# A graph network's last layer: matmuls of a tile in the same TensorE step as its transposes

### What does this kernel compute?

```python
def _L1_gnn_ref(x, src, dst, theta_w, theta_b, phi_w, phi_b):
    x_src = x[src]
    x_dst = x[dst]
    theta_x = (x_dst - x_src) @ theta_w.T + theta_b
    phi_x = x_src @ phi_w.T + phi_b
    e = jax.nn.relu(theta_x + phi_x)
    out = jax.ops.segment_max(e, dst, num_segments=x.shape[0])
    return jnp.where(jnp.isfinite(out), out, 0.0)
...
x = _layernorm(x + _L0_gnn_ref(...), axis=-1)
x = _layernorm(x + _L1_gnn_ref(x, src, dst, ...), axis=-1)
```

### What does the change do?

On TensorE and ScalarE the lags of three stages fall by one, and TensorE's order becomes: transposes of tile c, best rows of tile c - 1, matmuls of tile c. The counter of normalized rows counts sub-tiles in place of tiles. In the steps that are unrolled, at the start and at the end, each scatter waits for its own sub-tile; in the loop the four wait for the whole tile, as before. VectorE's stages and their lags stay, but for the counter.

```diff
@@ -494,9 +494,13 @@
 
             def scatter_tails(t):
                 s = t.slot(2)
-                pool.wait_ge(l1["rows"], t.n + 1)
-                pool.nop(nofuse=True)
+                if t.k is not None:
+                    pool.wait_ge(l1["rows"], 4 * t.n + 4)
+                    pool.nop(nofuse=True)
                 for g in range(SUB):
+                    if t.k is None:
+                        pool.wait_ge(l1["rows"], 4 * t.n + g + 1)
+                        pool.nop(nofuse=True)
                     pool.indirect_dma_start(
                         out=out, out_offset=bass.IndirectOffsetOnAxis(
                             ap=tail_i[:, t.slot(4), g:g + 1].bitcast(U32), axis=0),
@@ -833,7 +837,7 @@
                                               agg[:, s, c, g * P:(g + 1) * P], ident[:, :])
                     mm.then_inc(M["best_bank"], 1)
 
-            pipeline(pe, NT, 4, [(2, best_rows), (0, edge_rows), (1, edge_mlp)])
+            pipeline(pe, NT, 4, [(0, edge_rows), (1, best_rows), (0, edge_mlp)])
 
 
         @block.scalar
@@ -997,7 +1001,7 @@
                 for g in range(SUB):
                     mm = act.activation(sq[:, s, g, :], d_rows[:, s, g, :], ACT.Identity,
                                         scale=inv[:, s, 0, g:g + 1], bias=neg[:, s, 0, g:g + 1])
-                mm.then_inc(M["rows"], 1)
+                    mm.then_inc(M["rows"], 1)
 
             def copies(t):
                 s = t.slot(2)
@@ -1017,7 +1021,7 @@
                     act.wait_ge(M["best"], 2 * t.n + o + 1)
                     act.activation(agg[:, s, o, :], zt[:, s, o, :], ACT.Relu, bias=cols[:, 4, o:o + 1]).then_inc(M["e"], 1)
 
-            pipeline(act, NT, 4, [(0, copies), (2, best_norm), (1, relu_e)])
+            pipeline(act, NT, 4, [(0, copies), (1, best_norm), (0, relu_e)])
 
 
         @block.vector
@@ -1376,7 +1380,7 @@
 
             def last_rows(t):
                 s = t.slot(2)
-                wait(dve, M["rows"], t.n - 1)
+                wait(dve, M["rows"], 4 * (t.n - 1))
                 for j in range(2):
                     dve.wait_ge(M["best_bank"], 2 * t.n + j + 1)
                     dve.tensor_tensor(d_rows[:, s, 2 * j:2 * j + 2, :],
```

### Where does the old version spend its time?

The page is one execution under the profiler, slowest core; times in us unless marked ns, Lnnn a source line. Parts: engine busy times, 40 slices in busy tenths (PEclk is TensorE's granted clock), DMA queues, the critical chain, the costliest instruction groups (busy, mean ns, idle before and its releaser), DMA issues.

```text
span 2280.5 us, 34017 instructions
## 1 busy us (share of the span) xinstructions
PE 1867.5 (82%) x8275; PEld 1181.5 (52%) x8275; DVE 1568.4 (69%) x4955; ACT 1062.2 (47%) x2235; POOL 1406.9 (62%) x1422
## 2 busy tenths in 40 slices
PE   4899999969999999687878787738788777877874
PEld 3688888856666666433333333325445444554442
DVE  9977777758999999778888888814444444444443
ACT  4133333313343434267777777734444434444442
POOL 6044444454444544377777777647777777777773
PEclk7999999989999999899999999968888888888887
DMA  3011111136666666279999999942333333333331
GB/s 85 15 68 65 65 65 65 65 119 171 177 189 173 187 174 217 67 260 334 342 341 339 337 342 339 318 114 73 85 89 90 93 97 97 96 98 99 99 99 46
DMA packets 242255, 353.15 MB, mean 155 GB/s; under 512 B 109491, under 2 KB 167599, under 8 KB 242086
## 3 DMA queue, kind: packets, MB, share of 16 engines
q1 hardware_dynamic: 149686, 183.15, 25.5%
q0 software_dynamic: 65856, 141.45, 19.5%
q10 hardware_dynamic: 26672, 28.09, 3.7%
HBM read 210.72 MB, written 180.47 MB: 172 GB/s over the span
## 4 chain that ended last, share of the span: by engine, by line
PE 23%; issue 20%; DVE 19%; POOL 17%; DMA 14%; ACT 5%; DVEq 1%; POOLq 1%; SPq 0%; ACTq 0%
POOL gathered_all L491 6%; PE bank L650 5%; POOL layer_all L528 4%; DMA layer_all<-d_sorted,node_i 4%; DMA gathered_all<-in_x_dram,ends_i 4%; POOL out_dram L500 4%; PE bank L817 3%; PE bank L819 3%; POOL node_x_all L491 3%; DVE layer_all L1249 3%; DMA out_dram<-node_x_all 3%; DMA node_x_all<-x_tab,ends_i 2%; PE bank L798 2%; PE bank L579 2%; PE bank L804 2%
## 5 line engine op out<-in xcount | busy, mean ns | idle before, releaser
L528 POOL DMA_INDIRECT layer_all<-d_sorted,node_i x392 | 391.4, 998 | 125.2 <-issue 109.3
L483 POOL DMA_INDIRECT sorted<-pay_t,place_i x196 | 192.9, 984 | 250.2 <-issue 191.9
L491 POOL DMA_INDIRECT gathered_all<-in_x_dram,ends_i x196 | 207.7, 1060 | 216.0 <-DVE ends_i L1185 161.8
L780 PE MATMUL bank<-layer_all,ident 128*128 128x512 f32 x392 | 198.7, 631 | 101.1 <-DVE layer_all L1325 101.0
L1410 DVE TENSOR_TENSOR_SCAN layer_all<-same_row,layer_all,bank 128x512 f32<-128x512 f32 x96 | 122.9, 1280 | 212.8 <-PE bank L819 212.8
L977 ACT ACTIVATE node_x_all<-bank,neg,inv 128x256 f32<-128x256 f32 x392 | 224.5, 573 | 56.6 <-DVE neg L1356 55.8
L500 POOL DMA_INDIRECT out_dram<-layer_all,tail_i x196 | 195.6, 998 | 79.1 <-issue 57.0
L491 POOL DMA_INDIRECT gathered_all<-x_tab,ends_i x196 | 188.4, 961 | 89.2 <-issue 60.1
L979 ACT ACTIVATE layer_all<-bank,neg,inv 128x256 f32<-128x256 f32 x392 | 225.8, 576 | 0.0
L491 POOL DMA_INDIRECT node_x_all<-x_tab,ends_i x196 | 185.2, 945 | 59.7 <-issue 58.2
L817 PE MATMUL bank<-h_xt,w_dst 128*128 128x512 f32 x392 | 217.1, 637 | 0.0
(11 more groups left out here) (188 smaller groups left out, 3753.0 us busy)
## 6 DMA issues: line engine op xcount, KB each, us to landing
node_x_all<-in_x_dram SPq DMA_DIRECT2D x97, 512.0 KB
x_tab<-layer_all SPq DMA_DIRECT2D x97, 512.0 KB, 3.7
out_dram<-node_x_all SPq DMA_DIRECT2D x97, 512.0 KB, 4.9
edge<-sorted SPq DMA_DIRECT2D x49, 520.0 KB, 4.3
d_sorted<-layer_all ACTq DMA_DIRECT2D x49, 512.0 KB, 3.3
layer_all<-d_sorted,node_i POOLq DMA_INDIRECT x392
sorted<-pay_t,place_i POOLq DMA_INDIRECT x196, 2.4
gathered_all<-in_x_dram,ends_i POOLq DMA_INDIRECT x196
```

Source lines behind the costliest of these rows:

```text
L483: pool.indirect_dma_start(out=table, out_offset=bass.IndirectOffsetOnAxis(ap=place_i[:, s, g:g + 1].bitcast(U32), axis=0), in_=pay_t[:, s, ...
L491: pool.indirect_dma_start(out=to[:, g, :], out_offset=None, in_=table, in_offset=bass.IndirectOffsetOnAxis(ap=idx[g], axis=0)).then_inc(do ...
L528: pool.indirect_dma_start(out=node_d[0:rows, s, j, :], out_offset=None, in_=d_sorted, in_offset=bass.IndirectOffsetOnAxis(ap=node_i[0:rows ...
L780: pe.matmul(z[i], ident[0:rows, 0:rows], node_d[0:rows, s, 2 * i:2 * i + 2, :].rearrange("p a d -> p (a d)"), start=False, stop=True).then ...
```

### How fast was the old version?

| what | before |
|---|---|
| time, median of 3 runs | 2282.22 us (2279.6 to 2284.67) |
| the profiled execution: its time, its span | 2282.21 us, 2280.5 us |
| busy share of the span: TensorE, VectorE, ScalarE, GpSimd | 82%, 69%, 47%, 62% |
| first gathers of tile 3 of the last layer | at 1532.53 us |
| GpSimd busy from 2100 to 2230 us | 98.82 of 130 us |
| TensorE busy from 2100 to 2230 us | 100.83 of 130 us, clock 0.88 |
| last scatter | 2268.96 us, for 0.98 us |

### What was predicted before the run?

The prediction took GpSimd's back-to-back gathers and scatters to bound the last layer, so steady gain 0; start 5, end 8.2 and 1.5 us sum to 14.7 us of 2282.2, about 2267 us, range 2261 to 2273 us.

### What happened to the run time?

Change in run time: -0.74%.

The changed kernel took 2264.36 us (median of 4 runs, 2262.5 to 2267.05); beside it the kernel before took 2281.77 us (4 runs). The ratio is 0.9926, with a 95% interval of 0.9914 to 0.9939: 17.4 us less.

The account below looks back on a forecast made before the run.

Parts of the forecast that it names:

- The direction and the two places: Whole kernel: faster, chance 0.89, with gains only at the last layer's start (5 us) and end (8.2 and 1.5 us).
- GpSimd bounds the steady part: Last layer's steady part: two gathers and the scatter with their gaps fill 600.9 of 600 us, 15.3 us a step.
- TensorE's shorter wait: Last layer's steady part: TensorE waits less on maximum and ReLU, but GpSimd's transfers stay as they were; gain 0.
- The forecast way to a slower kernel: Steady part: TensorE's serial step at a lower clock outgrows GpSimd's by 0.5 us, costing 22 us, near 2290 us; slower 0.05.
- The start's 5 us: Layer's start: GpSimd's 5.55 us gap ahead of tile 3's gathers shrinks to 0.30 us as its end indices come earlier.
- 8.2 us for the matmuls of tile 47: Layer's end: best rows of tile 47 can start at 2237.18 us instead of 2245.41 us, no longer behind tile 47's matmuls.
- 1.55 us for the scatters of the last tile, 48: Layer's end: the first scatter waits for one of four normalizing operations, which take 2.07 us together; gain 1.55 us.
- from there the chain of tile 48 is as before: Layer's end: after the earlier best rows of tile 47, tile 48's chain was taken as unchanged, up to its normalizing operations.

### Why was the prediction right, and where it was off?

**The direction and the two places: right.** The prediction put the gain at the start and at the end of the last layer and none between. With GpSimd's transfers as marks, the start lost 5.25 us, the end 12.77 us, and the 697 us between changed by 0.04 us. The main cause of the 17.4 us is the new order of TensorE's and ScalarE's stages, which took GpSimd's wait at the layer's start away and cut its waits at the end: with this order alone the kernel took 2266.78 us against 2282.5 us, 15.7 us less. With nothing but each of the last scatters waiting for its own sub-tile, in the old order, it was 1.7 us less by the medians (2279.71 against 2281.43 us), not clear of the runs' spread; by the timeline the first scatter of the last tile came 1.47 us closer to its normalizing operations.

**GpSimd bounds the steady part: right.** Its twelve transfers a tile stand back to back before and after, 15.28 us a step. With two of the four scatters of each tile left out, the step fell to 13.53 us in the old order and 14.33 us in the new.

**"TensorE's shorter wait" in the steady part: it holds only under GpSimd.** The prediction said that a shorter wait of TensorE on maximum and ReLU buys nothing under GpSimd. In the complete kernels the wait for ScalarE did get shorter, 1.49 us a tile against 2.17 us, and it bought nothing: TensorE waited for gathers instead, 96.1 us in 600 against 37.7 us. But the order as such doesn't shorten it. Where the transposes need not wait for gathers, their copies queue on ScalarE behind the former tile's ReLU, and TensorE's best rows wait for what follows the copies, the same-row copy: 2.80 to 2.86 us in the first eleven tiles of the changed kernel. With two of the four scatters left out it was 2.87 us a tile throughout, against 2.17 us for the ReLU in the old order. So where GpSimd doesn't bound the step, the new order costs 0.8 us a tile: with half of the scatters the kernel took 2225.26 us in the new order and 2203.25 us in the old (one run each). The forecast way to a slower kernel, TensorE's step growing past GpSimd's 15.3 us, had this much behind it; by the 14.33 us of that run it stayed 0.95 us away.

**The start's 5 us: the size was right, the account incomplete.** The prediction named one wait, that of GpSimd's gathers for the end indices of tile 3, which VectorE makes behind its scan of tile 0. With this wait alone taken away, by moving two of VectorE's stages a step back, the gap went (5.55 to 0.30 us), but the first scatter then waited 3.66 us for the rows of tile 0, and the kernel took 2280.39 us against 2282.5 us, not clear of no change. The full 5.25 us needed the rows of tile 0 earlier as well; the new order has them 5.3 us ahead of their scatter. The prediction did not look at this second wait; that its 5 us came out whole was luck in so far.

**The end: the mechanism was right, the clock's term was missing.** The prediction took 8.2 us for the matmuls of tile 47 that no longer stand ahead of its best rows, and 1.55 us for the scatters of the last tile, 48, that wait singly; these measured 8.08 and 1.47 us. The step that failed is "from there the chain of tile 48 is as before". Its transposes and matmuls took 3.23 us less in the profiled execution, with TensorE's granted clock at 1.00 where the kernel before had 0.50 and 0.54. This doesn't need the new order: in the old order with VectorE's stages moved the clock was 1.00 there too, and the end took 37.03 us in place of 40.05. Against that run the change is worth 9.75 us at the end, close to the 9.55 us of the two terms. The measured terms without the clock, 5.25 + 9.55 = 14.8 us, lie 2.6 us under the measured 17.4 us, within its interval (0.9914 to 0.9939, or 14 to 20 us). Whether the new order regularly has the higher clock at the end stays open. Of three profiles of complete kernels in the old order two had the low level in the matmuls of tile 48, of two in the new order none did; but in one of the two its transposes ran partly at the low level. The mean clock of the whole program, known for every run, was 0.915 to 0.926 in the old order with VectorE's stages in place, 0.937 to 0.944 with them moved, and 0.934 to 0.946 in the new order; it doesn't tell the end from the rest.

### What carries over to other kernels?

Where one engine runs back to back through a pipelined layer, a new order on the others is worth only what it takes off that engine's waits at the layer's ends: read the first step in which it stands still and the chain behind its last full step. When one wait is taken away, look a few instructions further for the next one that the same late work sets; here it took most of the gain back until both went. And a wait that an engine no longer has for one producer may come back through another engine's queue: shorten the bounding engine's work in both orders and compare the steps before calling the new order shorter.

### What did the runs show of the hardware that was not expected?

TensorE's granted clock over the steady 600 us was 0.85 in the kernel before, 0.91 in the one after and 0.90 in the old order with VectorE's stages moved, and TensorE was busy for 475.11, 444.17 and 453.41 us, yet the step was 15.28, 15.28 and 15.30 us. A mean clock 7% higher thus changed nothing in the steady part, where GpSimd bounds the step, while the low level in a few microseconds of the last 40, where TensorE is on the path, cost 3 us.
